# Value and output weights merged into one projection, in fp32, with the maxima moved inside the rotation

**Profile.** One profiled execution on the slowest core, in us unless ns is written; L12 is line 12 of the kernel. 1 busy time (PEld: TensorE's weight loads), 2 busy tenths in 40 slices (PEclk: granted clock), 3 DMA queues, 4 the chain that ended last, 5 costly groups with the idle time before them and its releaser, 6 DMA issues.

```text
span 616.9 us, 16214 instructions
## 1 busy us (share of the span) xinstructions
PE 520.2 (84%) x5136; PEld 409.1 (66%) x5136; DVE 472.4 (77%) x1124; ACT 398.7 (65%) x1692; POOL 384.2 (62%) x522
## 2 busy tenths in 40 slices
PE   0767998988888898988899888899888888988872
PEld 0545876876667776766677666677766676767661
DVE  5955897766898768888678678887689867865587
ACT  7378777776666668665667665666776666576620
POOL 5646677656565676765686555766667556753645
PEclk9989999999999999999999899999999999989998
DMA  6065545432434334243333324342343433230000
GB/s 198 13 119 122 108 78 103 87 62 56 99 75 95 56 57 87 55 94 72 68 64 69 85 54 94 72 86 51 61 87 61 98 72 67 43 70 25 8 14 18
DMA packets 99882, 44.72 MB, mean 72 GB/s; under 512 B 72480, under 2 KB 91552, under 8 KB 99840
## 3 DMA queue, kind: packets, MB, share of 16 engines
q1 hardware_dynamic: 99840, 44.20, 34.6%
HBM read 9.83 MB, written 2.10 MB: 19 GB/s over the span
## 4 chain that ended last, share of the span: by engine, by line
DVE 35%; PE 35%; ACT 15%; issue 10%; POOL 2%; DMA 1%; DVEq 1%; ACTq 0%; SPq 0%; POOLq 0%
DVE prod L760 8%; ACT prob L546 5%; ACT values L573 5%; DVE gsel L800 5%; DVE z L692 5%; DVE gprob L793 5%; PE ps_o L987 4%; PE ps_qk L1010 4%; PE ps_p L950 4%; PE ps_t L931 3%; PE ps_s L915 3%; DVE z L681 3%; PE ps_qk L1012 3%; PE ps_qk L1011 3%; DVE neg_max L824 2%
## 5 line engine op out<-in xcount | busy, mean ns | idle before, releaser
L546 ACT ACTIVATE prob<-ps_s,neg_max 128x80 f32<-128x80 f32 x512 | 159.8, 346 | 101.9 <-DVE neg_max L824 101.9
L760 DVE TENSOR_TENSOR prod<-ps_qk,angle 128x512 f32<-128x512 f32 x248 | 153.1, 680 | 1.6 <-issue 0.8
L468 POOL TENSOR_TENSOR prob_seg<-prob,rden 128x512 f32<-128x512 f32 x64 | 66.7, 1043 | 99.2 <-DVE rden L728 99.0
L573 ACT COPY values<-ps_v 64x256 f32<-64x256 f32 x256 | 93.7, 366 | 43.7 <-PE ps_v L869 40.2
L546 ACT ACTIVATION_READ_ACCUMULATOR prob<-ps_s,neg_max 128x1 f32 x512 | 115.7, 226 | 0.0
L455 POOL TENSOR_TENSOR roped<-prod 128x512 f32<-128x512 f32 x64 | 83.6, 1306 | 47.7 <-DVE prod L760 47.0
L1010 PE MATMUL ps_qk<-xT_hi,wqk_hi 128*128 128x512 f32 x124 | 58.6, 472 | 46.8 <-DVE z L681 32.2
L915 PE MATMUL ps_s<-kbd,qT 128*64 128x160 f32 x1024 | 86.6, 313 | 0.0
L456 POOL TENSOR_TENSOR roped<-prod 128x512 f32<-128x512 f32 x64 | 83.4, 1304 | 0.0
L915 PEld LDWEIGHTS ps_s<-kbd,qT 128*64 128x64 f32 x1024 | 67.0, 141 | 14.8 <-issue 14.2
L987 PEld LDWEIGHTS ps_o<-probT_seg,values 64*64 64x64 f32 x2048 | 64.7, 134 | 15.4 <-issue 11.2
(11 more groups left out here) (114 smaller groups left out, 1072.6 us busy)
## 6 DMA issues: line engine op xcount, KB each, us to landing
kbd<-roped SPq DMA_DIRECT2D x252, 64.0 KB, 2.1
qT<-roped SPq DMA_DIRECT2D x120, 128.0 KB, 2.4
x_in<-in_x SPq DMA_DIRECT2D x8, 256.0 KB, 3.0
x_res<-in_x SPq DMA_DIRECT2D x8, 256.0 KB, 3.4
out_dram<-r_x SPq DMA_DIRECT2D x32, 64.0 KB, 1.6
angle<-in_cos SPq DMA_DIRECT2D x16, 64.0 KB, 2.5
angle<-in_sin SPq DMA_DIRECT2D x16, 64.0 KB, 2.2
qT<-in_wqk SPq DMA_DIRECT2D x2, 256.0 KB, 5.3
```

Source lines behind the costliest of these rows:

```text
L468: pool.tensor_tensor(prob_seg[:, r, :, :], prob[:, r, :, 0:SEG], recip.to_broadcast([P, HALF, SEG]), ALU.mult)
L546: last = nc.scalar.activation(prob[:, r, i, :], score[:, i // 4, i % 4, :], ACT.Exp, bias=neg_max[:, r, i:i + 1], accum_out=den[:, r, i:i ...
L573: last = nc.scalar.copy(values[DH * hp:DH * hp + DH, (u + LEAD_QK) % JOBS, s, :, :].rearrange("p c d -> p (c d)"), ps_v[SEG * s:SEG * s + ...
L760: last = nc.vector.tensor_tensor(prod[:, r, k, :].rearrange("p (t q) -> p t q", q=P), bank[:, part, :].rearrange("p (t q) -> p t q", q=P), ...
```

**Old kernel.**

- Time, median of 3 runs: 621.06 us (618.87 to 621.64)
- Span of the profiled execution: 616.9 us
- PE, DVE, ACT, POOL busy: 84%, 77%, 65%, 62%
- Chain that ended last, by engine: DVE 35%, PE 35%, ACT 15%, issue 10%
- DVE L760, rotation, x248: 153.1 us busy
- PE busy from 232 to 364 us: 117.12 of 132 us
- DVE busy from 232 to 364 us: 105.87 of 132 us
- ACT busy from 232 to 364 us: 87.08 of 132 us

**Task.**

```python
xn = rmsnorm(x, norm_w)
q, k, v = split(xn @ w_qkv)                 # 16 heads of 64
q, k = rope(q), rope(k)
# per segment of 64 tokens, 16 memory keys/values (pmk, pmv) in front
scores = q_s @ k_s.T * 64 ** -0.5           # causal inside the segment
attn = softmax(scores)
out = concat_heads(attn @ v_s) @ w_out + b_out
x = layernorm(x + out)
x = layernorm(x + sum_e weight_e * (x @ expert_w[e] + expert_b[e]))   # gated
```

**Patch.** The value weights and the output weights are multiplied once, ahead of the loop, into one matrix per head (128 x 128). A value row of a head is then 128 wide and already projected to the output, so probabilities times values accumulates directly into `ps_p`, one step earlier (job n-2), and `ps_o`, `outT` and their copy are gone. The projection is plain fp32 from an unsplit copy `xT`: four matmuls of 64 stationary columns and 512 moving columns per job, in place of three fp32r ones of 128 and 512. ScalarE copies the result in two 128 x 512 copies, in place of four 64 x 256. The copies of the transposed probabilities now stand between the first four and the last four exponentials, and VectorE's maxima between the two halves of the rotation. The transposes of the next group's x move from the end of step 1 to step 2, and some loads and preparatory work ahead of the loop are rearranged.

```diff
             def values_of(m, i):
                 h, j = i // 4, i % 4
-                wait(pe, v_copied, m)
+                wait(pe, pv_copied, m)
                 wait(pe, t_copied, m - LEAD_QK)
-                tok = slice(j * P, j * P + P)
-                mm(ps_v[:, 0, :], xT_hi[:, tok], wv_hi[:, h, :], start=True, stop=False)
-                mm(ps_v[:, 0, :], xT_hi[:, tok], wv_lo[:, h, :], start=False, stop=False)
-                mm(ps_v[:, 0, :], xT_lo[:, tok], wv_hi[:, h, :], start=False, stop=True).then_inc(v_ready, 1)
+                for s in range(SEGS):
+                    tok = slice(j * P + SEG * s, j * P + SEG * s + SEG)
+                    for hp in range(2):
+                        last = mm(ps_pv[SEG * hp:SEG * hp + SEG, s, :], xT[:, tok],
+                                  wz[:, h, hp, :, :].rearrange("p c n -> p (c n)"), start=True, stop=True,
+                                  skip_group_check=True)
+                last.then_inc(pv_ready, 1)
...
# TensorE, directly behind the scores of job n
+                p = n - 2
+                if inside(p):
+                    wait_apart(pe, t_copied, p + 1, (ld["ident"], 16))
...
+                    for s in range(SEGS):
+                        rows = slice(SEG * s, SEG * s + SEG)
+                        mm(ps_p[rows, 0, P * t:P * t + P], probT_pm[:, rows], pmv_out[:, h, :],
+                           start=h == 0 and t == 0, stop=False, skip_group_check=True)
+                    for c in range(CH):
+                        for s in range(SEGS):
+                            rows = slice(SEG * s, SEG * s + SEG)
+                            last = mm(ps_p[rows, 0, P * t:P * t + P], probT_seg[:, c, rows],
+                                      values[:, (u - 2) % JOBS, s, c, :], start=False, stop=h == 1 and c == CH - 1,
+                                      skip_group_check=True)
+                    last.then_inc(p_ready, 1)
...
-                p = n - 3
...
-                    mm(dst, probT_pm[:, (u - 3) % 4, :], pmv_out[:, h, :], start=h == 0 and t == 0, stop=False,
-                       skip_group_check=True)
-                    for c in range(CH):
-                        last = mm(dst, outT[:, (u - 3) % 2, c, :], wout_sb[:, CH * h + c, :], start=False,
-                                  stop=h == 1 and c == CH - 1, skip_group_check=True)
-                    last.then_inc(p_ready, 1)
...
-                    for c in range(CH):
-                        for s in range(SEGS):
-                            for hp in range(2):
-                                rows = slice(DH * hp, DH * hp + DH)
-                                last = mm(ps_o[rows, 0, P * c + SEG * s:P * c + SEG * s + SEG],
-                                          values[rows, (u - 2) % JOBS, s, c, :],
-                                          probT_seg[rows, u % 2, c, SEG * s:SEG * s + SEG], start=True, stop=True,
-                                          skip_group_check=True)
-                    last.then_inc(o_ready, 1)
...
# ScalarE
+            def copy_values(v, i, n):
+                act.wait_ge(pv_ready, v + 1)
+                wait(act, p_ready, n - 1)
+                for s in range(SEGS):
+                    last = nc.scalar.copy(values[:, i % JOBS, s, :, :].rearrange("p c n -> p (c n)"), ps_pv[:, s, :])
+                last.then_inc(pv_copied, 1)
...
+                if inside(n):
+                    act.wait_ge(max_done, n + 1)
+                    wait(act, norm_done, n - 1)
+                    exponentials(u % 2, range(CH))
                 if inside(n - 1):
                     act.wait_ge(t_ready, n)
-                    wait(act, o_ready, n - 2)
-                    nc.scalar.copy(probT_seg[:, (u - 1) % 2, :, :].rearrange("p c q -> p (c q)"), ps_t[:, 0, :])
-                    wait(act, p_ready, n - 4)
-                    nc.scalar.copy(probT_pm[:, (u - 1) % 4, :], ps_v[:, 0, 0:P]).then_inc(t_copied, 1)
+                    wait(act, p_ready, n - 1)
+                    nc.scalar.copy(probT_seg[:, :, :].rearrange("p c q -> p (c q)"), ps_t[:, 0, :])
+                    nc.scalar.copy(probT_pm[:, :], ps_pv[:, 0, 0:P]).then_inc(t_copied, 1)
                 if inside(n):
...
+                    exponentials(u % 2, range(CH, HALF)).then_inc(exp_done, 1)
...
-                    nc.scalar.copy(outT[:, u % 2, :, :].rearrange("p c q -> p (c q)"), ps_o[:, 0, :]
-                                   ).then_inc(o_copied, 1)
...
# VectorE: rope(m, i, part) holds the two rotations of a part that stood here in a loop over both parts
-                    for part in range(2):
-                        dve.wait_ge(qk_ready, 2 * m + part + 1)
...
+                    rope(m, i, 0)
+                if inside(n):
+                    r = u % 2
+                    dve.wait_ge(s_ready, n + 1)
+                    nc.vector.tensor_reduce(neg_max[:, r, :].rearrange("p (b i) -> p b i", b=2), score, AX.X,
+                                            ALU.max, negate=True).then_inc(max_done, 1)
+                if inside(m):
+                    rope(m, i, 1)
...
# behind the gate's chain of small operations
-                if inside(n):
-                    r = u % 2
-                    dve.wait_ge(s_ready, n + 1)
-                    nc.vector.tensor_reduce(neg_max[:, r, :].rearrange("p (b i) -> p b i", b=2), score, AX.X,
-                                            ALU.max, negate=True).then_inc(max_done, 1)
```

More of the change, by code:

```diff
@@ L110, in post_norm_layer @@
         kbd = [sb(f"kbd{h}", [P, CH, 2, TILES * SEGS, KEYS]) for h in range(2)]
-        values = sb("values", [P, JOBS, SEGS, CH, DH])
+        values = sb("values", [P, JOBS, SEGS, CH, DIM])
         wqk_raw = qT[1][:, :, :].rearrange("p a b -> p (a b)")
-        wv_raw = roped[:, 1, :, :].rearrange("p a b -> p (a b)")
+        wvt_raw = values[:, 4, :, :, :].rearrange("p s c n -> p (s c) n")
+        wv_raw = values[:, 7, :, :, :].rearrange("p s c n -> p (s c n)")
         neg_max = sb("neg_max", [P, 2, HALF])
@@ L131, in post_norm_layer @@
         x1 = sb("x1", [P, TILES, DIM])
+        pm_raw = x1[:, :, :].rearrange("p t d -> p (t d)")
+        pmk_sb = pm_raw[:, 0:256].rearrange("p (a b c) -> p a b c", b=2, c=PM)
+        pmv_sb = pm_raw[:, 256:512].rearrange("p (a b) -> p a b", b=2 * PM)
+        bias_part = pm_raw[0:96, :].bitcast(BF16)
         x1T = sb("x1T", [P, P])
@@ L173, in post_norm_layer @@
         w_split = sem("w_split")
-        wv_scaled = sem("wv_scaled")
-        wv_rounded = sem("wv_rounded")
-        wv_split = sem("wv_split")
+        wvt_ready = sem("wvt_ready")
+        wvt_copied = sem("wvt_copied")
+        wz_ready = sem("wz_ready")
+        wz_scaled = sem("wz_scaled")
         exp_rounded = sem("exp_rounded")
@@ L311, in residual, with projected_first, projected @@
         def residual(g, u):
-            group, t = (g, 0) if u == JOBS - 1 else (g - 1, u + 1)
+            group, t = (g, u - 6) if u in (6, 7) else (g - 1, u + 2)
             return (group, t) if t < TILES and inside(group, GROUPS) else None
+        def projected_first(g, u):
+            return [LEAD_QK - 2] if at(g, u, 0, 0) else []
+        def projected(g, u):
+            m = JOBS * g + u + LEAD_QK
+            if at(g, u, 0, 0):
+                return [LEAD_QK - 1, LEAD_QK]
+            if isinstance(g, int) and g < 0:
+                return [m - 2] if m >= 2 else []
+            return [m] if inside(m) else []
         def run(eng, step, first=2):
@@ L334, in _ @@
             sp.dma_start(wqk_raw[:, 0:QUAD], wqk[:, 0:QUAD]).then_inc(ld["wqk0"], 16)
-            sp.dma_start(wv_raw, wv).then_inc(ld["wv"], 16)
+            for h in range(2):
+                pairs = wv_raw[:, HALF * DH * h:HALF * DH * (h + 1)].rearrange("p (c s d) -> p s c d", c=CH, s=2)
+                for s in range(2):
+                    heads = slice(CH * DH * (2 * h + s), CH * DH * (2 * h + s + 1))
+                    sp.dma_start(pairs[:, s, :, :], wv[:, heads].rearrange("p (c d) -> p c d", d=DH)
+                                 ).then_inc(ld["wv"], 16)
             sp.dma_start(ident_sb[:, :], ident).then_inc(ld["ident"], 16)
@@ L375, in step @@
                     load_experts()
+                if at(g, u, 0, 4):
+                    sp.wait_ge(exp_split, 1)
+                    sp.dma_start(bias_raw, expert_bias.to_broadcast([96, EXPERTS * DIM])).then_inc(ld["exp_bias"], 16)
                 if u == 3 and inside(g, GROUPS):
@@ L435, in step @@
                     pool.memset(bias_rows[:, :], 0.0).then_inc(bias_zeroed, 1)
-                if u == 6 and inside(g, GROUPS):
+                if u == 5 and inside(g, GROUPS):
                     pool.wait_ge(ld["row_bias"], 16)
@@ L495, in place_pm, with round_xT, exponentials @@
                                .to_broadcast([P, 2 * CH, TILES * SEGS, PM])).then_inc(pm_placed, 1)
+            def round_xT(g):
+                act.wait_ge(xT_ready, JOBS * (g + 2))
```

(149 more changed lines are left out.)

58 lines of the change are left out of this document (20 added, 38 removed).

**Predicted.** It took a loop between TensorE and VectorE, closing once in two steps, to bound the kernel: 621 + 36 (products) - 12 (ScalarE) - 8 (end) + 2 (start) = 639 us; it predicted 638 us, range 606 to 662.

**After the run.** Slower: a run takes 17.5% more time than it did.

The changed kernel takes 729.17 us (median of 3 runs, 727.63 to 729.51) against 621.06 us: a ratio of 1.175 (95% interval 1.169 to 1.181). The profiled execution has a span of 727.3 us against 616.9 us, 110.4 us more. The prediction of 638 us (606 to 662) had the direction and missed the size by far.

What follows compares the result with a forecast made beforehand.

Steps and rivals of the forecast that it cites:

- Longer value products, shorter outputs: TensorE's stretch up to the gate's logits: value products cost 2.2 us more, outputs give back 0.8 us per two-step loop; 36 us net.
- the other falls under DVE's stretch: The second output product per loop runs during VectorE's 8.88 us of rotation, gate and expert weighing; its shortening counts nothing.
- the sum: The forecast's addition over the whole kernel: 621 + 36 - 12 - 8 + 2 = 639 us.
- ScalarE's relief, 12 us: ScalarE's cheaper copies save about 0.9 us a step and come back where ScalarE closes a loop; 12 us allowed.
- The end, 8 us: In the last steps, the new order and one product fewer save about 8 us.
- the start, 2 us: Ahead of the loop, slower value products cost 2 us.
- The other side named in the prediction: ScalarE and late maxima pace most loops, longer value products fit into gaps: about 600 us; chance of faster 0.25.
- 20 us of savings: The 12 us allowed for ScalarE's cheaper copies and the 8 us saved in the last steps.

**Why the prediction was right about the direction and wrong about the size.**

The main cause of the 729.17 us is that TensorE's stretch between the weighing of the experts and the next gate, which is on the chain that sets the end once in two steps, got longer in three ways: the next group's x came too late, the clock was granted at half behind longer waits, and the value product itself is longer. With the transposes and copies of x brought forward the kernel took 689.62 us, 39.5 us less. With only the idle gap of TensorE filled, by products whose result nobody reads, it took 700.57 us, 28.6 us less. With both it took 658.38 us, 70.8 us less, still 38.3 us above the kernel before, and that rest is the value product in the main.

- **Longer value products, shorter outputs: right.** The prediction put a value product at 1.8 us against 0.69, twice per loop of two steps, and the outputs at 1.3 to 1.5 us against 2.2, with one of the two outputs per loop on the chain; net 1.3 us a loop, 36 us in all. At full clock the value product measured 1.87 us and the outputs 1.09 us, a net of 2 x 1.18 - 1.10 = 1.26 us. Without the two other costs an ordinary loop took 18.9 us against 17.8 us, and the span between the eighth step and the last scores grew by 33.3 us. That such a product is on the chain nearly in full was shown by cutting it to 0.46 us: the loop fell by 2.6 of 2.8 us, and the kernel from 658.38 to 591.29 us. It helped that 64-column products run in pairs: eight instructions of 512 columns took 1.87 us, while full-width ones took 0.89 us for eight instructions of 128 columns, from which I estimate 3.56 us for eight of 512, a factor of 1.9. The Trainium skill, "TensorE: Matmul & The Clock Gate", Part 3, says that products in different column groups of the array run concurrently; the trace agrees, with that estimated factor of 1.9 for two.
- **The clock: missed.** This is a step that failed. The prediction counted the output product that falls under VectorE's stretch (rotation, gate, weighing of the experts) as neither gain nor loss ("the other falls under DVE's stretch"). It was a loss. VectorE's stretch stayed at 8.9 us, so the 1.1 us that TensorE no longer works there became idle time: its wait for the weighing of the experts grew from 1.34 us to 2.81 us on average, of which the shorter output accounts for 1.1 us; where the other 0.4 us come from was not looked into. Behind that wait the clock was granted at 1.2 GHz, the next value product took 2.94 us in place of 1.87, and query/key products in front of it 0.43 us in place of 0.23. The granted clock fell from 0.984 to 0.906. Eight products without use, laid into the gap of every second step, raised it to 0.955 and saved 28.6 us. The same page of the Trainium skill, Part 1, says that the chip sets this clock by how busy TensorE has been recently; this trace agrees, since with more work the clock rose from 0.906 to 0.955.
- **The transposes of x: missed.** This is the other step that failed: the sum put them at nothing without a word, though the diff moves them behind the transposes of the probabilities and their copies behind the exponentials. TensorE then waited 3.74 us once per group for the low part of x, and half clock came with that wait too; the loop concerned took 26.8 us in place of 18.4. With transposes and copies earlier, six such waits fell from 22.4 to 1.6 us in all and the kernel to 689.62 us. This was the largest single term that the sum left out: 39.5 us alone, and 42.2 us where the gap was filled already.
- **ScalarE's relief, 12 us: wrong.** ScalarE lost 58 us of busy time, its share of the chain fell from 15% to 7%, and its idle time before the value copies rose from 44 to 257 us. But that was no time saved: with the two other costs gone an ordinary loop is 1.1 us longer than before, where the value and output products alone make 1.26 us, so at most 0.2 us a loop can be ScalarE's.
- **The end, 8 us, and the start, 2 us: wrong in small.** From the start of the last scores to the end the kernel takes 41.2 us against 40.1 us, so nothing came back. The first eight steps end 12.9 us later (107.9 against 95.0 us), part of which is the late x; with x early it is 6.8 us (101.8 us).
- **The other side named in the prediction**, ScalarE and the maxima pacing most loops and the value products fitting into gaps, fell: with the maxima back behind the gate the kernel with both costs removed took 662.8 us against 658.38 us, and the cut value product took 67.1 us off.

That the direction was right rests on the one term that was right: the sum's 18 us were 36 us for the products, less 20 us of savings of which nothing was found, plus 2 us for the start, and it left out the two costs that came to 70.8 us.

**What to carry to other kernels.**

Removing work from TensorE where it waits anyway isn't free: count how long it will then idle, compare with gaps in the trace that kept the full clock, and price the work behind the gap at both clocks. When a diff drops a buffer, follow every user of the old one; here the dropped PSUM bank had also carried the transposes of x, and where those went cost as much as the products that the change was about. Cheaper copies on ScalarE brought no time here while TensorE, which they wait for, got more to do.

**What the runs showed of the hardware.**

From 120 to 600 us of the changed kernel each of the 27 waits of TensorE of 2.5 to 3.7 us went with a stretch at half clock. In the kernel before, with 24 waits for the experts of at most 1.5 us, there were three such stretches, and with the gap filled and x early, with waits of at most 1.5 us too, there was one; the mean granted clocks were 0.906, 0.984 and 0.988. So a wait of 1.5 us mostly kept the full clock, not always. 216 products whose result nobody reads, about 1.8 us in each of 27 gaps, made the kernel 28.6 us faster. An operation of VectorE on 128 x 8 elements, the scaling of the gate's exponentials, took 1.29 us in most loops, and 0.23 us at 377.68 us, in a moment when GpSimd was idle; that GpSimd is why was not tested.
